# Two graph attention layers on one core: residual products in one block per half, bank freed before the comparisons, leftover tiles one by one

## The diff under test

In `project`, VectorE now handles a quad in this order: mask, reduction and product of the quad two before, bank freed, then the comparisons of the present quad, then the sum of the picked sources. In `aggregate`, the residual products of a column half run as one block behind pair three and pair seven, where they stood in thirds behind pairs two, three, four and six, seven, eight. The leftover runs tile by tile with the number of tiles that a half needs; before, that number was rounded up to groups of five.

```diff
@@ setup
-                    nc.vector.tensor_scalar(tl[0:NW, 2:3], tl[0:NW, 2:3], float(-SPAN), None, ALU.add)
-                    dve.drain()
-                    nc.vector.tensor_scalar(batches[0:NW, :], iota[0:NW, 0:-(-TE // BATCH)], float(BATCH), tl[0:NW, 2:3], ALU.mult, ALU.is_lt)
-                    dve.drain()
-                    nc.vector.tensor_reduce(tl[0:NW, 2:3], batches[0:NW, :], AX.X, ALU.add).then_inc(dve_steps, 1)
+                    nc.vector.tensor_scalar(tl[0:NW, 2:3], tl[0:NW, 2:3], float(-SPAN), 0.0, ALU.add, ALU.max).then_inc(dve_steps, 1)
@@ project, VectorE
                     def compare(g, par, s, turn):
-                        dve.wait_ge(pick_done, done0 + g + 1)
                         dve.wait_ge(row_in[s], 16 * turn + row0 + 16)
...
-                    def collect(g, par, s=0, far=None):
+                    def collect(g, par):
...
                         dve.drain().then_inc(pick_free, 1)
-                        if far is not None:
-                            compare_rest(g, par, s, far)
-                        last = nc.vector.tensor_reduce(gathered_e[:, ds(g * QUAD * H, QUAD * H)].rearrange("p (a h) -> p a h", a=QUAD),
+
+                    def sum_sources(g):
+                        return nc.vector.tensor_reduce(gathered_e[:, ds(g * QUAD * H, QUAD * H)].rearrange("p (a h) -> p a h", a=QUAD),
                                                        chosen[:, :].rearrange("p (a h t) -> p a h t", a=QUAD, t=NT), AX.X, ALU.add)
-                        if far is not None:
-                            last.then_inc(row_free, 1)
+
+                    def quad(g, par, s, turn, far):
+                        collect(g, par)
+                        compare(g, par, s, turn)
+                        compare_rest(g, par, s, far)
+                        sum_sources(g).then_inc(row_free, 1)
 
                     def tq(g, par, i, s, slot, r, more):
                         if s == 3 and not (isinstance(i, int) and i == NT - 1):
                             split_lo(i + 1, 1 - slot)
-                        compare(g, par, s, i)
-                        collect(g, par, s, more)
+                        quad(g, par, s, i, more)
...
@@ aggregate, the leftover of every engine
                         with eng.If(more > 0):
                             with eng.Fori(0, more) as j:
-                                for m in range(BATCH):
-                                    body(start(lo + SPAN + BATCH * j + m), off * BATCH + BATCH * j + m, off + j, m, g)
+                                body(start(lo + SPAN + j), off + j, g)
@@ aggregate, TensorE
-                            if 2 <= i < 5:
-                                residual(t, 0, i - 2)
-                            if 6 <= i < 9:
-                                residual(t, 1, i - 6)
+                            if i in (3, 7):
+                                for q in range(3):
+                                    residual(t, i // 4, q)
```

More of the change, by code:

```diff
@@ L29 @@
 TCOL = TE + SPAN + 6
-BATCH = 5
 ROWSTEP = 8192
@@ L216, in setup @@
             itile = arena[:, 4608:4608 + NW]
-            batches = arena[:, 11024:11024 + -(-TE // BATCH)]
             gfwd = arena[:, 4700:4700 + QUAD]
@@ L888, in tq @@
                             split_lo(i + 1, 1 - slot)
-                        compare(g, par, s, i)
-                        collect(g, par, s, more)
+                        quad(g, par, s, i, more)
                     def plain(g, par, more):
-                        compare(g, par, g % QUAD, NT)
-                        collect(g, par, g % QUAD, more)
+                        quad(g, par, g % QUAD, NT, more)
                     dve.drain().then_inc(lo_ready, 1)
@@ L898, in _ @@
                     schedule(dve, tq, plain, any_far)
-                    collect(G, 0)
-                    collect(G + 1, 1)
+                    for m in range(2):
+                        collect(G + m, m)
+                        sum_sources(G + m)
+                        dve.drain()
                 @block.tensor
@@ L1017, in _ @@
                     for g in range(2):
-                        lo = nc.s_assert_within(dve.value_load(lo_i[0:1, g:g + 1], min_val=0, max_val=TE), 0, TE + BATCH,
+                        lo = nc.s_assert_within(dve.value_load(lo_i[0:1, g:g + 1], min_val=0, max_val=TE), 0, TE + 1,
                                                 skip_runtime_bounds_check_because="a half starts in front of an edge tile, or behind the last")
@@ L1262, in aggregate @@
                 sem(f"ag{n}_{m}") for m in "aux wone used agg_done agg_free epi vec scaled var inv nb".split()]
-            got_x = [sem(f"ag{n}_xgot{m}") for m in range(BATCH)]
+            got_x = sem(f"ag{n}_xgot")
             idx_x_ready, aux_x_ready, wone_x_ready, used_x, held_x = [
@@ L1275, in start @@
             def start(k):
-                return nc.s_assert_within(k, 0, TE + BATCH, skip_runtime_bounds_check_because=
+                return nc.s_assert_within(k, 0, TE + 1, skip_runtime_bounds_check_because=
                                           "every half starts in front of an edge tile, or behind the last")
@@ L1314, in gather, with half_x @@
                                                        bounds_check=NPAD - 1, oob_is_err=False)
-                    def half_x(k, e, j, m, g):
+                    def half_x(k, e, g):
                         pool.wait_ge(idx_x_ready, e + 1)
                         hold(pool, SLOTS).then_inc(held_x, 1)
-                        gather(gbuf[2 * SLOTS], idx_x).then_inc(got_x[m], 16)
+                        gather(gbuf[2 * SLOTS], idx_x).then_inc(got_x, 16)
                     def node_tile(t, par, begin=0):
@@ L1565, in node_tile @@
                         pair(t, 9, par)
-                        leftover(dve, some, t, lambda k, e, j, m, g: half_x(k, e, t, g))
+                        leftover(dve, some, t, lambda k, e, g: half_x(k, e, t, g))
                         if before is not None:
@@ L1605, in weighted, with half_x @@
                                 yield
-                    def half_x(k, e, j, m, par, g):
+                    def half_x(k, e, par, g):
                         pe.wait_ge(wone_x_ready, e + 1)
@@ L1610, in half_x @@
                         pe.wait_ge(held_x, e + 1)
-                        pe.wait_ge(got_x[m], 16 * j + 16)
+                        pe.wait_ge(got_x, 16 * e + 16)
                         for _ in weighted(par, g, wone_x, gbuf[2 * SLOTS]):
@@ L1669, in node_tile @@
                                 logits(early)
-                            if 2 <= i < 5:
-                                residual(t, 0, i - 2)
-                            if 6 <= i < 9:
-                                residual(t, 1, i - 6)
-                        leftover(pe, some, t, lambda k, e, j, m, g: half_x(k, e, j, m, par, g))
+                            if i in (3, 7):
+                                for q in range(3):
+                                    residual(t, i // 4, q)
+                        leftover(pe, some, t, lambda k, e, g: half_x(k, e, par, g))
                         for bank in (*agg[par], ps[4 + par]):
```

## The computation

```python
h = maximum(layernorm(x), 0)
def gat_conv(x, edge_index, W, a_src, a_dst, bias, heads, out_ch, concat):
    ei = _add_self_loops(edge_index, n); src, dst = ei
    xl = (x @ W).reshape(n, heads, out_ch)
    alpha_src = einsum('nhc,hc->nh', xl, a_src); alpha_dst = einsum('nhc,hc->nh', xl, a_dst)
    e = leaky_relu(alpha_src[src] + alpha_dst[dst], 0.2)
    e = exp(e - segment_max(e, dst)[dst])
    alpha = e / (segment_sum(e, dst)[dst] + 1e-16)
    return segment_sum(xl[src] * alpha[:, :, None], dst) + bias
h1 = relu(layer_norm(gat_conv(h, ..., heads=4, out_ch=256), g1, be1)) + (h @ Wr1 + br1)
h2 = layer_norm(gat_conv(h1, ..., heads=1, out_ch=768), g2, be2) + (h1 @ Wr2 + br2)
out = x + h2
```

## The kernel as it stood

| | value |
|---|---|
| median of three runs | 2749.1 us (2747.25 to 2754.16) |
| profiled execution: own time, span | 2744.02 us, 2742.3 us |
| mean granted TensorE clock | 0.934 |
| busy TensorE, VectorE, ScalarE, GpSimd | 2191.0, 1634.1, 459.0, 1346.6 us |
| layer one's aggregation, 1000 to 1192 us: busy TensorE, GpSimd; DMA share | 191.53, 152.71 us; 0.92 |
| layer two's aggregation, 2100 to 2300 us: busy TensorE, GpSimd; DMA share | 173.84, 167.19 us; 0.87 |
| 1296 to 1346 us: busy TensorE, granted clock, DMA share | 27.55 us, 0.69, 0.14 |
| 2530 to 2582 us: busy TensorE, granted clock, DMA share | 26.52 us, 0.67, 0.29 |

### Profiler output for the unedited kernel

How to read it: one execution, slowest core, us unless ns; L and a number is a source line. 1 busy time by engine, 2 the same in 40 slices (tenths; PEclk the granted TensorE clock), 3 DMA queues, 4 the chain that set the end, 5 groups by cost and what they waited for, 6 DMA issues and landing times. The chain is left out here.

```text
span 2742.3 us, 56532 instructions
## 1 busy us (share of the span) xinstructions
PE 2191.0 (80%) x16936; PEld 1541.4 (56%) x16937; DVE 1634.1 (60%) x4663; ACT 459.0 (17%) x974; POOL 1346.6 (49%) x1559
## 2 busy tenths in 40 slices
PE   1286888872999999999699288887488888888686
PEld 0186676751666666666366288886255455455343
DVE  6664777776567667765476555555355555554354
ACT  1242111112111221211011211111111111111111
POOL 1520000002888878786576200000488888888585
PEclk9999999985999999999799699998699999999798
DMA  3343444433899999998496444443688888888483
GB/s 114 124 172 123 141 143 143 142 108 129 307 338 321 330 330 334 332 329 302 157 317 209 147 146 144 143 144 114 195 286 282 290 295 284 283 293 271 146 289 119
DMA packets 205625, 604.60 MB, mean 220 GB/s; under 512 B 43612, under 2 KB 50944, under 8 KB 205423
## 3 DMA queue, kind: packets, MB, share of 16 engines
q0 software_dynamic: 113120, 380.96, 40.8%
q1 hardware_dynamic: 92302, 221.68, 24.2%
HBM read 628.84 MB, written 56.14 MB: 250 GB/s over the span
## 5 line engine op out<-in xcount | busy, mean ns | idle before, releaser
L1312 POOL DMA_INDIRECT whi<-xl_d,idx_t x686 | 744.9, 1086 | 161.2 <-issue 153.9
L199 POOL TENSOR_TENSOR spare<-spare 128x1 f32<-128x1 f32 x510 | 143.3, 281 | 943.6 <-DVE idx_t L1022 807.8
L1453 DVE TENSOR_TENSOR arena<-arena 128x256 f32<-128x256 bf16 (+1 forms) x1000 | 272.0, 323 | 285.1 <-PE ps L1663 241.0
L1603 PE MATMUL ps<-whi,arena 128*64 128x384 f32 x1600 | 316.7, 522 | 117.0 <-DMA whi<-xl_d,idx_t 79.3
L1312 POOL DMA_INDIRECT wlo<-xl_d,idx_t x294 | 336.0, 1143 | 84.2 <-issue 83.0
L1598 PE MATMUL ps<-whi,arena 128*64 128x256 f32 x2400 | 288.7, 389 | 44.8 <-DVE arena L1453 35.9
L1625 PE MATMUL ps<-whi,wlo 128*128 128x384 f32 (+1 forms) x1100 | 254.2, 371 | 0.0
L1598 PEld LDWEIGHTS ps<-whi,arena 128*64 128x64 f32 x2400 | 162.4, 138 | 142.9 <-issue 67.1
L1603 PEld LDWEIGHTS ps<-whi,arena 128*64 128x64 f32 x1600 | 107.2, 142 | 240.8 <-issue 181.0
L1598 PE MATMUL ps<-wlo,arena 128*64 128x256 f32 x1640 | 211.2, 390 | 18.5 <-DMA wlo<-xl_d,arena 14.8
L1625 PEld LDWEIGHTS ps<-whi,wlo 128*128 128x128 f32 x1100 | 191.5, 192 | 54.0 <-issue 45.1
(11 more groups left out here) (286 smaller groups left out, 3281.7 us busy)
## 6 DMA issues: line engine op xcount, KB each, us to landing
arena<-qrow_d SPq DMA_DIRECT2D x208, 256.0 KB, 3.4
arena<-hT_d SPq DMA_DIRECT2D x50, 384.0 KB, 3.1
arena<-in_x SPq DMA_DIRECT2D x48, 384.0 KB, 3.3
xl_d<-arena SPq DMA_DIRECT2D x50, 256.0 KB, 2.2
arena<-xl_d SPq DMA_DIRECT2D x25, 512.0 KB, 7.0
hT_d<-arena SPq DMA_DIRECT2D x25, 512.0 KB
arena<-hT_d SPq DMA_DIRECT2D x25, 512.0 KB, 3.6
wlo<-hT_d SPq DMA_DIRECT2D x25, 512.0 KB
```

The lines of the kernel that those rows point to most:

```text
L199: return pool.tensor_tensor(spare[:, slot:slot + 1], spare[:, 7:8], spare[:, 7:8], ALU.mult)
L1312: return pool.indirect_dma_start(out=buf, out_offset=None, in_=xl_d[n][:, :], in_offset=bass.IndirectOffsetOnAxis(ap=ap, axis=0), bounds_c ...
L1453: last = nc.vector.tensor_tensor(wone[:, i % SLOTS, g, :, :], onehot[par][:, g, i, :].unsqueeze(1).to_broadcast([P, H, HALF]), w_w[par][:, ...
L1603: nc.tensor.matmul(rows_of(agg[par][b], g)[:, 0:CUT], weights[:, 0, :], rows[:, b * CUT:(b + 1) * CUT], start=begin, stop=False, skip_grou ...
```

## Expected

It took TensorE to bound layer one's aggregation, serial leftovers to lie on the end's path and projections to wait for VectorE. 2749 - 56 - 2 - 30 = 2661 us, 2664 with a small block loss; range 2635 to 2695.

## On the chip

The kernel now needs 3.2% less time.

The changed kernel takes 2661.3 us (median of four runs, 2658.55 to 2666.15) beside 2748.18 us for the kernel before: a ratio of 0.9684, with a 95% interval of 0.9661 to 0.9708. The profiled execution has a span of 2660.9 us, 81.4 us less than before, and a mean granted clock of 0.947.

The account below looks back on a forecast made before the run.

Parts of the forecast that it names:

- the leftover: Extra edge tiles of both layers: dropping four of five in each gains 56 us, plus 2 us for the clock.
- the projections: TensorE's waits ahead of the source picks in both projections: an earlier start of the picks gains 30 us.
- the residual blocks: Residual products of the aggregations, run as blocks: taken as 0, with a small loss that moves 2661 to 2664 us.
- The argument from the data: Aggregations: about 8.5 tiles per half and one half of 49 past ten, so one extra tile, not five.
- the four serial rounds: Four extra tiles in each layer's group, all on the end's path: 29.4 us and 26.7 us, together 56 us.
- The 2 us set aside for an earlier clock: End of the leftover groups, TensorE's clock at half speed: an earlier return may give another 2 us.
- 0.3 us for each of some 100 waits: TensorE's waits ahead of the source picks in the projections: each loses roughly 0.3 us, 30 us of 105.0.
- VectorE's own work stays: Projections: VectorE's work remains, so only 30 us of TensorE's 105.0 us idle ahead of the picks goes.
- which five slots in flight should cover: Layer one's aggregation: a residual block of about 5 us is covered by five slots in flight, cost taken as 0.
- order alone doesn't shorten: Layer one's aggregation: TensorE is busy 191.53 of 192 us, and reordering its products doesn't shorten that; 0 us.

## Looking back

### Why the prediction came out near, with all three of its terms off

The forecast was 2664 us and 2661.3 us was measured. It is near by luck: the leftover and the projections gave 25 us more than was counted, and the residual blocks, counted as nothing, took 26 to 29 us. The three parts as measured singly, 74.5 + 38.1 - 29 = 84 us, add up to the 87 us of the whole change within their noise.

**The leftover run tile by tile instead of in groups of five: predicted 58 us of gain, measured 74.5 us** (the kernel before with this alone: 2667.48 us beside 2741.93 us). This is the main cause of the gain. Each layer has one half that needs an eleventh edge tile, and it was rounded up to five; the two layers now run 2 extra tiles where they ran 10. The argument from the data (8.5 edge tiles for a half on average, only one half in 49 over ten) and the time read for the four serial rounds, 29.4 us in layer one and 26.7 in layer two, were right: layer one's node tile with the leftover fell by 28.8 us. The term was too small because the sum ended with the leftover. The next node tile paid as well, 39.8 us where an ordinary one takes 31.3: GpSimd could not issue its gathers until the fifth extra tile was under way, so TensorE waited 3.99 us for the first and began at half the clock (3.68 us for a pair that takes 1.95). With one extra tile the next node tile takes 32.1 us. The 2 us set aside for an earlier clock covered a fraction of this. Some 70 us of the 74.5 lie in the two aggregations (797.0 to 758.3 us and 737.0 to 705.6 us for 24 tiles); the cause of the other 4 to 5 us stays open.

**VectorE's new order in the projections: predicted 30 us of gain, measured 38.1 us** (that order alone: 2703.86 us beside 2741.93 us). The mechanism, an earlier start of the source picks, was right. The step "0.3 us for each of some 100 waits" gave 30 us of idle time, and 19.7 us of it came (105.0 to 85.3 us ahead of the picks): the trace before lists 75 such waits, and they lost 0.26 us each. Two terms weren't in the sum. In layer two's projection TensorE waited 1.53 us once per node tile, and behind 13 of 22 such waits its granted clock dropped to 0.50 for about 3 us; with the new order this wait is 1.18 us, the clock stays at 1.00, and the matmuls there take 19.3 us less (275.5 to 256.2). The trace of the kernel before had it: the mean clock between 1620 and 1820 us was 0.93 though TensorE was busy for 88% of it. In layer one's projection VectorE set the pace even where no wait was listed, a quad every 3.04 us. There "VectorE's own work stays" was right of the work, but not of the time that it takes: between the product and the sum of the sources VectorE stood idle for 0.55 us per quad, the comparisons now fill that time, and TensorE takes a quad every 2.93 us.

**The residual products in one block per column half: predicted 0 to 3 us of loss, measured about 29 us of loss.** With these products put back in thirds between the pairs and the rest of the change kept, the kernel took 2629.26 us, a ratio of 0.9578 to the kernel before, against 0.9684 for the whole change. This is the step that failed: that a block of about 5 us is something "which five slots in flight should cover". It compared the block with the depth of GpSimd's ring of gathered rows. The ring covers the block itself, but not what follows it: four pairs stand in a row behind a tile's first block, TensorE takes them 1.8 us apart, and the gathers, whose DMA engines were 92% busy in layer one before (327 GB/s), don't land that fast. In 16 of 17 tiles TensorE waits for a transfer ahead of the last of the four, 1.75 us on average. GpSimd's pause with a full ring, about 1.1 us behind the block in 14 of these tiles, isn't what starves TensorE: in the three tiles without it TensorE waited 2.1 to 2.6 us in all. An ordinary tile of layer one grew from 31.3 to 32.3 us, and TensorE idled 11.6 us in 192 where it had idled 0.5. That it is the transfers and not the pace at which GpSimd issues them was shown by moving half of every row with the same number of gathers: with blocks the kernel then took 2605.21 us, with thirds 2635.89 us, and layer one's tile 30.2 against 31.3 us. Half rows change both the rate of delivery and the time until one gather has landed, and no run separates these two.

The Trainium skill, in "DMA: Bandwidth & Descriptors" (Specifications), puts what HBM gives one core at about 358 GB/s; this case's trace goes above that, with 391 GB/s between 1285 and 1295 us of the kernel before, so the 319 to 341 GB/s in the stretches with blocks aren't shown to be HBM's limit. The Trainium skill, in "Perfetto Trace Analysis" (Matmul Optimizations), asks for matmuls "back-to-back in batches", for the sake of the power that the engine scales. The trace agrees in part: a block takes 4.35 us where three separate thirds take 4.77 us, though the granted clock is 1.00 with either between 1000 and 1192 us, and with half rows this makes the blocked kernel the faster one; with whole rows the batch costs more in starved pairs than it saves.

That "order alone doesn't shorten" layer one was wrong in both directions, then: order shortens TensorE's work by about 1.1 us per tile (31.3 to 30.2 us with half rows), and with whole rows the waits for transfers take back more than that, so the tile is 1 us longer.

What stays open is layer two's share of the blocks' cost. Layer one's 24 tiles account for 22.6 of the 29 us. Layer two's took 720.3 us with blocks and 718.9 us without, but kernels with the same aggregation differ by 13 us there, and the trace with thirds is that of the slowest of four executions (2638.33 us where the median is 2629.26).

### What to carry to other kernels

A rounded-up loop count costs more than its empty rounds: look at the stage behind them, which starts without what would have been fetched ahead. Before work is gathered into a block on the consumer, look at how fast the consumer runs behind the block and how busy the supplier is, not only at how deep the ring is; here the block cost time with the DMA engines 90% busy and paid with them 65% busy. And where a stretch shows a mean clock under 1.00 with TensorE mostly busy, look for one regular wait per round: here the clock stayed up once that wait was 0.35 us shorter, and the matmuls of the stage took 19.3 us less.

### What the runs showed of the hardware that was not expected

- In layer two's projection a wait of TensorE of 1.53 us was followed in 13 of 22 cases by a fall of the granted clock to 0.50, with eight matmuls of 384 columns at up to 2.77 us instead of 1.57; a wait of 1.18 us in the same place, with VectorE's new order, was in none of 20. Before one of the waits with a fall TensorE had been busy without a gap for some 11 us (1738.48 to 1749.61).
- Products of the same kind and array shape run faster in one stretch: 18 matmuls of 512 columns took 4.35 us together, and 1.59 us for each six when products of another array shape (128 by 64) stood between.
- In layer two's aggregation half the bytes gained nothing clear of noise (the whole kernel with thirds took 2635.89 us against 2629.26 us), though the DMA share there is 0.84 to 0.87 with whole rows; GpSimd issues nearly without a pause (167 us busy in 200, and gaps of 0.15 to 0.3 us between gathers).
